# Final scatter of a graph kernel: 14 of 392 columns moved row by row from SyncE and ScalarE

**Profiler page.** The page is one execution under the profiler, slowest core; times in us unless marked ns, Lnnn a source line. Parts: engine busy times, 40 slices in busy tenths (PEclk is TensorE's granted clock), DMA queues, the critical chain, the costliest instruction groups (busy, mean ns, idle before and its releaser), DMA issues. The chain is left out here.

```text
span 4703.1 us, 43660 instructions
## 1 busy us (share of the span) xinstructions
PE 1643.0 (35%) x11155; PEld 1264.4 (27%) x11155; DVE 2719.7 (58%) x7417; ACT 837.3 (18%) x1563; POOL 3244.6 (69%) x3175
## 2 busy tenths in 40 slices
PE   6825532455555651330115544245554000000000
PEld 1211212455554551330114444234343000000000
DVE  8957764888888886851325242167775666661000
ACT  1001102233332330100001111034443111100000
POOL 0057777777777774677764777777775777767777
PEclk9967766788887885555555555566666555555555
DMA  7031141111111113001000000111121222210000
GB/s 254 15 126 26 28 146 40 39 40 42 40 42 38 42 43 122 24 14 14 14 12 17 24 25 25 26 45 53 53 56 44 59 59 59 59 33 13 13 13 12
DMA packets 152129, 217.11 MB, mean 46 GB/s; under 512 B 57498, under 2 KB 130034, under 8 KB 149874
## 3 DMA queue, kind: packets, MB, share of 16 engines
q1 hardware_dynamic: 46914, 147.30, 8.9%
q0 software_dynamic: 101008, 54.93, 6.8%
q10 hardware_dynamic: 4032, 12.85, 0.7%
HBM read 119.82 MB, written 111.09 MB: 49 GB/s over the span
## 5 line engine op out<-in xcount | busy, mean ns | idle before, releaser
L398 POOL DMA_INDIRECT XS<-x_table,idx_i x784 | 846.6, 1080 | 246.6 <-issue 243.3
L398 POOL DMA_INDIRECT got<-x_table,dst_i x392 | 384.0, 980 | 381.2 <-DMA x_table<-XS 250.1
L401 POOL DMA_INDIRECT x_table<-put,row_i x392 | 397.0, 1013 | 193.1 <-issue 123.4
L398 POOL DMA_INDIRECT XS<-x2s_table,kept x392 | 418.3, 1067 | 124.2 <-issue 124.2
L398 POOL DMA_INDIRECT got<-aug_table,src_i x392 | 402.1, 1026 | 129.9 <-issue 119.2
L401 POOL DMA_INDIRECT pay_table<-put,XS x392 | 402.1, 1026 | 119.5 <-issue 119.5
L401 POOL DMA_INDIRECT out_dram<-XS,kept x392 | 376.5, 961 | 150.0 <-issue 127.2
L909 PE MATMUL J_ps<-hot_lo,hot_hi 128*128 128x392 f16 x1584 | 362.7, 367 | 246.6 <-DVE hot_lo L1357 246.6
L941 PE MATMUL J_ps<-XS 128*128 128x196 f16 x1584 | 185.0, 281 | 439.4 <-PEq L351 439.3
L1095 DVE TENSOR_REDUCE sums<-XS 128x28 f32<-128x896 f32 (+1 forms) x113 | 108.7, 962 | 351.9 <-DMA XS<-x_table,idx_i 338.3
L941 PEld LDWEIGHTS J_ps<-XS 128*128 128x128 f16 x1584 | 156.1, 110 | 456.2 <-issue 450.7
(11 more groups left out here) (395 smaller groups left out, 4942.6 us busy)
## 6 DMA issues: line engine op xcount, KB each, us to landing
XS<-key_rows SPq DMA_DIRECT2D x99, 256.0 KB
x_table<-XS SPq DMA_DIRECT2D x1, 14112.0 KB, 36.8
aug_table<-XS SPq DMA_DIRECT2D x1, 14112.0 KB, 38.1
HD<-in_x_dram SPq DMA_DIRECT2D x2, 6272.0 KB, 21.3
x_table<-in_x_dram SPq DMA_DIRECT2D x1, 12544.0 KB, 54.3
XS<-x_table,idx_i POOLq DMA_INDIRECT x784, 2.4
XS<-x_table SPq DMA_DIRECT2D x28, 448.0 KB, 3.2
out_dram<-XS ACTq DMA_DIRECT2D x28, 448.0 KB, 2.6
```

Source lines behind the costliest of these rows:

```text
L398: return pool.indirect_dma_start(dest, None, table, bass.IndirectOffsetOnAxis(ap=rows, axis=0))
L401: return pool.indirect_dma_start(table, bass.IndirectOffsetOnAxis(ap=rows, axis=0), data, None)
```

**Old kernel.**

- time, median of three (range): 4704.6 us (4700.86 to 4710.61)
- profiled execution, its own time: 4704.87 us
- its span: 4703.1 us
- GpSimd (POOL) busy: 3244.6 us, 69%
- VectorE (DVE) busy: 2719.7 us, 58%
- ScalarE (ACT) busy: 837.3 us, 18%
- DMA, mean over the span: 46 GB/s

**Computes.**

```python
def _L3_gnn_ref(node_f, src, dst):
    out_deg = jnp.clip(jax.ops.segment_sum(ones, src, num_segments=n), 1.0)
    in_deg = jnp.clip(jax.ops.segment_sum(ones, dst, num_segments=n), 1.0)
    x = node_f * jax.lax.rsqrt(out_deg)[:, None]
    agg = jax.ops.segment_sum(x[src], dst, num_segments=n)
    return agg * jax.lax.rsqrt(in_deg)[:, None]
...
h = jnp.maximum(_layernorm(x, axis=-1), 0.0)
x = x + _L3_gnn_ref(h, src, dst)
```

**Patch.** A helper `scatter_by_row` is added and called at the end of SyncE's program (columns 0 to 6) and of ScalarE's (columns 7 to 13). It waits as GpSimd does, then for each of the 128 partitions reads seven row numbers from SBUF into registers and issues seven DMAs of one row of 128 bytes, each with its address from a register; that makes 896 DMAs on each engine. Their completions go to four semaphores for each engine. GpSimd leaves these 14 columns out and keeps 378. The code is unrolled.

```diff
--- before.py
+++ after.py
@@ -336,11 +336,13 @@
         x3_ready, x3_stored = sem("x3_ready"), sem("x3_stored")
         node_loaded, node_used, node_ready, node_stored = (
             sems("node_loaded"), sems("node_used"), sems("node_ready"), sems("node_stored"))
+        sp_written, act_written = (*d_stored, *keyrow_in), (*drow_in, *attr_loaded)
         nodes_done, row8_ready, out_written = sem("nodes_done"), sem("row8_ready"), sem("out_written")
 
         G4_GROUPS = [(0, 4), (4, 8), (8, 12), (12, 16), (16, 20), (20, 22), (22, 24), (24, 26), (26, 27), (27, 28)]
         GROUPS = [(0, 4), (4, 8), (8, 12), (12, 14)]
         SCORE_UNITS = [(c, c + 2) for c in range(0, CHUNKS - 2, 2)] + [(CHUNKS - 2, CHUNKS - 1), (CHUNKS - 1, CHUNKS)]
+        BY_ROW = C // 2
         PRIME = 16
         FULL = 16 * C
         primer_row = bias.rearrange("(a n) -> a n", a=1)
@@ -349,6 +351,19 @@
 
             eng.wait_ge(s, n)
             eng.sem_inc(s, -n)
+
+        def scatter_by_row(eng, engine, t0, written):
+
+            eng.wait_ge(row8_ready, 1)
+            eng.wait_ge(nodes_done, 1)
+            for p in range(P):
+                _, rows = nc.values_load_multi_w_load_instructions(
+                    row8_i[p:p + 1, t0:t0 + BY_ROW], [engine], min_val=0, max_val=NP + EP + P - 1,
+                    skip_runtime_bounds_check_because="dest_rows makes node rows below NP or spare rows NP + edge")
+                for j, row in enumerate(rows):
+                    eng.dma_start(out[bass.ds(row, 1), :], R8[p:p + 1, t0 + j, :]).then_inc(written[p % 4], 16)
+            for s in written:
+                eng.wait_ge(s, 16 * BY_ROW * P // 4)
 
         def dst_unsorted(eng):
 
@@ -497,11 +512,11 @@
             pool.wait_ge(nodes_done, 1)
             for c in range(CHUNKS):
                 pool.wait_ge(row8_ready, c + 1)
-                for t in range(c * C, (c + 1) * C):
+                for t in range(max(c * C, 2 * BY_ROW), (c + 1) * C):
                     scatter(out, row8_i[:, t:t + 1], R8[:, t, :]).then_inc(out_written, 16)
             pool.wait_ge(fix_ready, 5)
             scatter(out, fix_row[1][:, 2:3], fix[:, 0:F]).then_inc(out_written, 16)
-            pool.wait_ge(out_written, 16 * (T + 1))
+            pool.wait_ge(out_written, 16 * (T + 1 - 2 * BY_ROW))
 
 
         @block.sync
@@ -654,7 +669,8 @@
                 for b in range(2):
                     take(sp, node_used[b])
                     sp.dma_start(node_in[b][:, :, :], nv[:, bass.ts(i * 2 + b, NC), :]).then_inc(node_loaded[b], 16)
-            sp.wait_ge(out_written, 16 * (T + 1))
+            scatter_by_row(sp, mybir.EngineType.SP, 0, sp_written)
+            sp.wait_ge(out_written, 16 * (T + 1 - 2 * BY_ROW))
 
 
         @block.scalar
@@ -823,6 +839,7 @@
                     root(NC)
                     take(act, node_ready[b])
                     act.dma_start(ov[:, bass.ts(c, NC), :], node_out[b][:, :, :]).then_inc(node_stored[b], 16)
+            scatter_by_row(act, mybir.EngineType.Activation, BY_ROW, act_written)
 
 
         @block.tensor
@@ -1986,7 +2003,7 @@
             link(v.scalar_tensor_tensor(out=fix[:, 0:F], in0=carry[:, :], scalar=fix_std[:, 0:1], in1=fix[:, 0:F],
                                         op0=ALU.mult, op1=ALU.add))
             dve.sem_inc(fix_ready, 1)
-            dve.wait_ge(out_written, 16 * (T + 1))
+            dve.wait_ge(out_written, 16 * (T + 1 - 2 * BY_ROW))
 
 
 _INS = ["x", "src", "dst", "edge_attr_16", "edge_weight", "L1_gnn_w", "L1_gnn_fc_w", "L1_gnn_fc_b", "L1_gnn_bias",
```

**Estimate beforehand.** The prediction took GpSimd's final scatters to bound the kernel, with the rows on SyncE and ScalarE hidden beside them: 4704.6 - 18.0 = 4686.6 us, given as 4687 us, range 4682 to 4850.

**After the run.** Change in run time: +2.6%.

The changed kernel took 4827.2 us (median of five; 4826.59 to 4829.93) against 4709.9 us for the kernel before in the same comparison: ratio 1.0256, 95% interval 1.0242 to 1.027. It is slower by about 117 us. The profiled execution took 4827.12 us, its span is 4825.0 us.

What follows compares the result with a forecast made beforehand.

Steps and rivals of the forecast that it cites:

- GpSimd is what ended the kernel before, and 14 columns at 1.285 us are worth 18.0 us: Final scatter: GpSimd's 392 scatters take 503.7 us and end the kernel; 14 columns fewer save 18.0 us.
- A row must stay under about 0.54 us to hide, 0.56 us to break even: SyncE and ScalarE, 896 single-row DMAs each: about 486 us to hide in; at 0.56 us a row, the old end.
- Issue and address of a row, without the read, cost some 0.35 to 0.42 us: Row DMAs: back-to-back issues start 0.32 to 0.40 us apart with fixed addresses; forming the address comes on top.
- The seven reads overlap or cost 0.1 us each: Register reads of a partition: if they overlap or one takes 0.1 us, a row is about 0.45 to 0.52 us.
- the likeliest case: Final scatter: rows at about 0.45 to 0.52 us, so SyncE and ScalarE end before GpSimd; 4687 us predicted.
- the strongest way to the other side: Register reads cost 0.4 us each in turn, a row 0.75 us, kernel ends at 4867 us; slower had chance 0.36.
- The stated range: Whole kernel's time: 4682 to 4850 us around the predicted 4687 us.
- the 1.1 us between a flag and the DMA behind the branch: Branch on the sorted flag, 10.91 to 12.01 us: signal, read, compare and branch together took 1.1 us.
- The chance given to faster, 0.56: Whole kernel: faster by over 0.2% with chance 0.56, within 0.2% with 0.08, slower with 0.36.
- contention with GpSimd: Final scatter: DMA engines only lightly loaded there, so nothing was added for contention.

**Why the prediction was wrong.**

The main cause first: ScalarE's 896 rows took 629.9 us, beside the 487.6 us that GpSimd needed for its part, and the kernel ended with ScalarE. Of the 629.9 us, 240 us are 128 register reads of seven row numbers, 1.87 us each. About another 30 us come from the first issue behind each read, 0.468 us in place of 0.233 us. With as many columns moved (0 to 6 and 8 to 14), but each read taking eight numbers from column 0 or 8 (0.84 us a read on ScalarE), the kernel took 4690.9 us, 0.9973 (0.9962 to 0.9984) of the time before; as changed it took 4827.2 us, 1.0256 (1.0242 to 1.027).

- **GpSimd is what ended the kernel before, and 14 columns at 1.285 us are worth 18.0 us: right.** Its scatters went from 505.0 us to 487.6 us, 17.4 us less. The end of the old one is this row of the timeline (start, duration):

```profile
4696.10 0.96 POOL L401 DMA_INDIRECT out_dram<-fix,fix_row  x1 [0.30 <-issue]
```

- **A row must stay under about 0.54 us to hide, 0.56 us to break even: right.** With SyncE alone moving seven columns a row took 0.60 us and the ratio was 1.0056; with the reads of eight it took 0.555 us on ScalarE, and the ratio was 0.9973. The limits hold for seven columns on an engine: with four on each, a row took 0.61 us on ScalarE and still hid, since 512 rows are fewer than 896. Both engines were done at least 180 us before GpSimd, and 0.9984 was measured.
- **Issue and address of a row, without the read, cost some 0.35 to 0.42 us: nearly right.** They measured 0.427 us on SyncE and 0.435 us on ScalarE in the changed kernel, of which the issue itself is 0.224 and 0.233 us, and two register instructions 0.066 us; the rest lies between the instructions and in the longer first issue behind each read, about 0.03 us a row on ScalarE. That alone would hide: with the row numbers read only once, 896 rows took ScalarE 355 us and SyncE 371 us, 0.40 and 0.41 us a row.
- **The seven reads overlap or cost 0.1 us each: this is the step that failed.** They come as one instruction, but it took 1.21 us on SyncE and 1.87 us on ScalarE, 0.17 and 0.27 us a row, which makes 0.60 and 0.70 us a row. The forecast had 0.45 to 0.52 us. So the likeliest case, 18 us faster, turned into 117 us slower. What was named as the strongest way to the other side, reads that each cost their own time (0.4 us, 4867 us), came close: 0.75 us a row against 0.70 us. But the reads do not each cost their own time (0.17 and 0.27 us a number for seven, 0.10 us for eight). The stated range reached up to 4850 us, so the measured 4827 us lies inside it; that is owed to the width left for the other side, whose own 4867 us lay outside, and not to the sum.
- **A better look at the rows of before was to be had.** The prediction took the read from the 1.1 us between a flag and the DMA behind the branch. The view by source line has the read itself, one number:

```profile
L356 SPq TENSOR_LOAD <-unsorted x1: 479/479/479, 11.0 to 11.0; - x1
...
L356 ACTq TENSOR_LOAD <-unsorted x1: 487/487/487, 11.1 to 11.1; - x1
```

If seven numbers cost no more than the one, that is 0.07 us a row; if each costs as much, 0.48 us a row. The slack of about 0.1 us a row lies between, so the outcome hung on how a read grows with its count, and no row of before showed that. The chance given to faster, 0.56, rested on the assumption alone.

Why seven cost so much: it depends on where the numbers begin and on what their count leaves over beyond fours. Columns 0 to 6 cost 1.21 us on SyncE and 1.28 us on ScalarE, columns 7 to 13 cost 1.78 us on SyncE and 1.87 us on ScalarE; the durations changed hands when the columns did, and each engine alone paid the same for columns 0 to 6 as beside the other. Four numbers from a multiple of four cost 0.56 us, eight 0.80 us. So a further aligned four costs 0.24 us. An estimate from these rows: if a loose number also costs one such piece of about 0.22 us, seven from column 0 are one piece of four and three loose ones, 0.56 + 3 x 0.22 = 1.22 us, and seven from column 7 are seven loose ones, 0.56 + 6 x 0.22 = 1.88 us. It fits, and it says that the four numbers from column 8 on, inside a read that begins at column 7, are not taken as one: with them as one piece the read would be 1.22 us. But how the pieces are cut was not tried one by one, and reads of eight were run from columns 0 and 8 only.

The Trainium skill, "DMA: Bandwidth & Descriptors", section "Latency and other measured facts", puts the floor of a register read (`tensor_load`) at about 600 ns. The trace has less, 0.48 us for one number and 0.56 us for four, and the measured figures are the ones that count here. An estimate from the page's figure for a read shared by seven rows is 0.09 us a row at least. As the price of the read of seven it would have made a row about 0.52 us, on the fast side; the trace does not agree, with 0.17 and 0.27 us a row.

The prediction put contention with GpSimd at nothing, and in the changed kernel that held: GpSimd's 378 scatters took 961 ns each at a pace of 1.287 us, before it was 961 ns and 1.285 us. Nor do the 896 DMAs themselves or the loading of their unrolled code explain ScalarE's 629.9 us, since with the numbers read once as many of them needed 355 us. But GpSimd was held up in another place: with the numbers read once and the rows written to one compact stretch, GpSimd lost 15 us in two pauses and the ratio was 0.9998 (0.9989 to 1.0008). What caused that stays open.

**What to carry to other kernels.**

An idle engine is free only up to the time its own sequencer needs: count its issue, its register work and its reads for one item, divide, and compare with the slack; here 0.60 and 0.70 us stood against 0.54. Count also what the instruction behind a read pays. Read several register values in one go, in fours from a multiple of four (columns 0, 4 and 8 were run): eight cost 0.8 us, seven badly placed ones 1.9 us. Where the margin is thin, move fewer items (four columns for each engine gave 9.5 us by the medians) before moving more, and look in the old trace for the one place that already does the operation.

**What the runs showed of the hardware that was not expected.**

- The duration of a register read depends on where it begins and on whether its count fills fours, more than on how many numbers it takes: 0.56 us (four, columns 0 to 3), 0.80 us (eight), 1.21 us (seven from 0) and 1.78 us (seven from 7), all on SyncE.
- ScalarE's issue took 0.233 us at the median, but up to 0.547 us; the long ones are those that follow a read, 0.468 us at the median. SyncE's are 0.269 us there, 0.332 us at most.
- GpSimd's scatters pause three times in the last stretch of every kernel run here, 145 to 146 us apart where they are short; the idle time is then 2.96 to 3.05 us in place of 0.30 us. What happens in a pause the trace doesn't tell, but with the numbers read once and the rows written to one compact stretch two of them grew to 8.16 and 12.65 us.
